# Six passes of graph layers on eight cores: heads divided earlier, three pieces of the last stage's first steps moved, loads reordered and held

## The chip, the cores and the metric

One Trainium2 chip, eight cores, each with its own eighth of the graphs and no exchange between them. The metric is the device time of one execution in microseconds, that of the slowest core, as the median of the runs.

## The reference, cut to what matters

x is (128, 64, 384) in fp32: 128 graphs of 64 tokens; adj is (128, 64, 64) of zeros and ones. Four blocks follow each other, each as x = layernorm(x + block(x, adj)).

```
block 0 (two layers):  u = h h^T / sqrt(D); a = softmax(u); delta = a * adj
                       attn = delta / (sum(delta) + 1e-10)
                       ctx = upper(attn) @ (h Wl + bl) + diag(attn) * (h Ws + bs) + lower(attn) @ (h Wr + br)
                       h = relu(layernorm(ctx) * g + beta)
block 1:  12 heads; scores = q k^T * scale + 2 adj; p = softmax; out = (p v) Wo + bo
block 2:  12 heads; scores = q k^T / sqrt(32) + beta * adj, masked where adj = 0; out = p v
block 3 (two layers):  m_left = h Wleft, m_right = h Wright
                       u = (h m_left^T) * upper(adj) + (h m_right^T) * upper(adj)^T
                       attn = exp(u / sqrt(D)) * adj / (sum + 1e-10)
                       h = relu(layernorm(attn @ (h Wlin + blin)))
```

The layer norms of block 3's layers divide by sigma + 1e-3.

## The kernel before, in words

**Tiles.** A core has 16 graphs, taken as 8 pairs (PAIRS): a pair is a tile of 128 rows (two graphs of 64 tokens) by 384. Every product with a weight matrix is done as three products in fp32r, since each operand is split into a high part (ScalarE's copy, xt_hi, w_hi) and the rest (VectorE's subtraction, xt_lo, w_lo). Feature-major products (`features`, queries and keys) take two pairs at once: 3 output chunks of 9 matmuls of 256 columns; token-major ones are 9 matmuls of 384 columns. All of them have line L526 (the helper `three`).

**Stages.** There are six passes over the 8 pairs, two for each of three stages: DIGCN (block 0, items n = 0 to 15), ATTN (blocks 1 and 2, items 16 to 31), REL (block 3, items 32 to 47). RUN is 16, LAST is 47. `over_steps` runs one list of steps for all engines; each engine has, for each stage, a body that it runs once a step, first DIGCN's, then ATTN's, then REL's. item(k) in a body is the item that entered k steps ago. The stages overlap: ATTN starts 2 steps before DIGCN's last input, REL likewise, so in steps 32 to 35 attention's last items (29 to 31) run beside the first items of REL (32 to 35).

**Order.** All order is written out by hand. Each engine works through its own instructions in order and waits on semaphore counts (the Count classes: `x_ready.upto(n)` is reached when item n is done). The pieces that matter here:

- SP (L419 to L492) issues all loads in one sequence: x(0), the first matrix in three chunks (first_in), x(1), edges(0), edges(1), matrices 1 and 2, x(2), vectors 0 to 2, edges(2) (held until pair 0's delta is done), x(3), the other vectors, beta and biases, x(4), edges(3), x(5) to x(7). In the last stage (L504) a step issues the edges of item(2), then stores the pair that is finished.
- `take_sides` (VectorE, L1299) multiplies the transposed attention of an item with its side masks, for `context` on TensorE (L586 transposes, L609 multiplies). Items 0 and 1 have it in `begin` (L1311), item 2 at the head of the body (L1352) of step 4.
- VectorE's attention body (L1452): `keep_scores` (sum with the mask and maxima, L1410, L1415), `take_lo` of the next input (L1146), for block 1 `largest` (L1421, L1426), then `divide` (L1432, L1440, L1447: reciprocals of the sums, times the mix). TensorE's (L761): transposes of the probabilities (L696), v, `score` (L724), `mix` (L741), transpose of the next input (L560; in block 2's later steps it stands ahead of `score`), a feature-major product, and for block 1 the projection and the transposes of the heads (L757).
- TensorE's last-stage body (L848): `product` (L810, the scores of an item), `features` (L814), the delta's transpose (L586), `value` (lin, one bank for all items), `context` (L613).
- ScalarE's: copies of the probabilities (L996), exponentials (L937, L1005), `take_hi` (L880, L885), `keep_features` (L1091), `keep_lin` (L1084), normalised outputs (`finish`, L920).
- VectorE's last stage: `take_logits` (L1494, L1500), `mask` and `guard` (L1176, L1177, L1192), `take_context` (L1209, L1215, L1220), scale and offset (L1244), `residual` (L1253), statistics of the sum (L1258, L1264); lin of item 47 is kept by VectorE (L1512).
- GpSimd: masks of an item from its edges (L1791, L1794), lin's bias (L1782), `ctx_scale` (L1679, L1684, L1687) and `z_scale` (L1650, L1653, L1656), three one-column operations each.

`xt_hi` and `whole_inputs` have four buffers, so `take_hi(36)` waits for `product(32)`:

```
                if n >= 4:
                    used = (value_ready[2], v_ready, u_ready)[stage_of(n - 4)]
                    act.wait_ge(*used.upto(n - 4))
```

Of the kernel before, what the change touches and what calls it, by code (L numbers as in the profile page):

```python
# [6 lines left out]
def four_graph_layers(nc, x, adj, adj_t, weights, vectors, qk_bias, beta, out):  # L7
# [56 lines left out]
    with ctx:  # L64
# [352 lines left out]
        def _(sp):  # L417
# [54 lines left out]
            load_edges(0)  # L472
            load_edges(1)
            load_matrix(1)
            load_matrix(2)
            load_x(2)
# [27 lines left out]
            def relational(s, item):  # L504
                if item(2) is not None:
                    load_edges(item(2))
                n = item(LAG[REL])
                if n is not None and n // PAIRS == ALL[-1]:
                    sp.wait_ge(*((last_ready, 1) if n == LAST else fin_ready.upto(n)))
                    sp.dma_start(out_t[n % PAIRS], normed[:, n % PAIRS]).then_inc(stored, 16)  # L510
                prefetch(2, s)
# [6 lines left out]
        def _(pe):  # L518
# [171 lines left out]

            def attention_steps():
# [69 lines left out]
                def body(s, item):  # L761
# [5 lines left out]
                    if fill:  # L767
                        transpose_x(next_input(s, item))
                    if item(4) is not None:
# [26 lines left out]
            def relational_steps():  # L796
# [17 lines left out]
                def features(first, m, chunks=range(C)):  # L814
                    if 0 in chunks:
                        pe.wait_ge(*xt_lo_ready.upto(first + 1))
                        if first % PAIRS == 0:
                            weights_split(first // PAIRS, m)

                        if m == 1:  # L820
                            pe.wait_ge(*m_out[0].upto(first + 1))
                        elif m_out[1].has(first - 1):
                            pe.wait_ge(*m_out[1].upto(first - 1))
                        else:
                            pe.wait_ge(*qk_kept[0].upto(first - 1))
                    last = feature_major(TWO_AT[m], first, m, chunks)
                    if C - 1 in chunks:
                        last.then_inc(m_ready[m].sem, 2)

# [18 lines left out]
                def body(s, item):  # L848
# [6 lines left out]
                    if first is not None:  # L855
                        features(first, m)
# [16 lines left out]
        def _(act):  # L873
# [115 lines left out]

            def attention_steps():  # L990
# [56 lines left out]
                def body(s, item):  # L1047
                    if item(5) is not None:
                        keep_probs_t(item(5))
                    if item(5) == RUN:  # L1050
# [19 lines left out]
            def relational_steps():  # L1070
# [8 lines left out]

                def keep_lin(n):  # L1080
                    act.wait_ge(*value_ready[0].upto(n))
                    if ctx_ready.has(n - 2):
                        act.wait_ge(*ctx_ready.upto(n - 2))
                    nc.scalar.activation(lin_values[:, n % 2], bank[:, LIN_BANK, 0:D], ACT.Copy  # L1084
                                         ).then_inc(value_raw[0].sem, 1)
# [25 lines left out]
                def body(s, item):  # L1111
# [12 lines left out]
                    if item(3) is not None:  # L1124
# [10 lines left out]
        def _(dve):  # L1135
# [136 lines left out]
            def digcn_steps():  # L1272
# [38 lines left out]
                def begin(s):  # L1311
# [36 lines left out]
                    else:  # L1348
                        scale_and_offset(0)
                        delta_of(2)  # L1350

                def body(s, item):  # L1352
# [4 lines left out]
                    if whole_n is not None:  # L1357
                        take_sides(whole_n)
# [27 lines left out]
                return body  # L1386

            def attention_steps():
# [63 lines left out]
                def body(s, item):  # L1452
# [7 lines left out]
                    if item(4) is not None:  # L1460
                        keep_scores(item(4))
                    take_lo(next_input(s, item))
                    if item(4) is not None and item(4) // PAIRS == 2:
                        largest(item(4))
                    if item(5) is not None:
                        divide(item(5))
# [19 lines left out]
            def relational_steps():  # L1486
                def take_logits(n):

                    b = n % 2
                    dve.wait_ge(*u_ready.upto(n))  # L1490
                    dve.wait_ge(*umask_ready.upto(n))
                    if logits_ready.has(n - 2):
                        dve.wait_ge(*logits_ready.upto(n - 2))
                    nc.vector.tensor_tensor(masked_u[:, b],  # L1494
                                            bank[:, u_bank(n), 0:2 * N].rearrange("p (m j) -> p m j", m=2),
# [392 lines left out]
```

## Time and profile before

| | |
|---|---|
| median of 3 runs | 377.93 us (377.12 to 378.43) |
| the profiled execution | 378.91 us |
| its span, slowest core (core 1) | 377.2 us |
| spans of the eight cores | 374.6 to 377.2 us |
| TensorE busy | 356.6 us, 95% |
| VectorE, ScalarE, GpSimd busy | 264.9, 210.7, 207.1 us |
| mean DMA rate | 64 GB/s |

Times are from the start of the span. A row of the timeline is: start us, length us, engine, line, operation, output <- input, shape, count, and in brackets the idle time of that engine ahead of it with what ended it. PE is TensorE's matmul, PEld its weight load, DVE VectorE, ACT ScalarE, POOL GpSimd, SPq SP's DMA issue. Lengths of one engine may overlap a little, since a successor starts while its predecessor drains. Many tiles lie in one buffer: graph_work and attn_work hold several.

### The profile page before, as it was taken

How to read it: one execution, taken by the hardware profiler on the slowest of the kernel's cores; microseconds unless marked ns; L12 is line 12 of the kernel's file. 1: busy time of each engine (PE TensorE's matmuls, PEld its weight loads, DVE VectorE, ACT ScalarE, POOL GpSimd, SP SyncE). 2: the span in 40 equal slices, each digit the busy share in tenths (PEclk: the TensorE clock that was granted, in tenths of full speed). 3: DMA queues.
4: the chain of work that ended last, by engine and by line, in shares of the span. 5: the costliest groups of instructions: out<-in, count | busy, mean ns of one | idle time of the engine just before them, and what ended most of it. 6: DMA issues, size and time to landing. Idle time of an engine off the chain costs nothing.

```text
span 377.2 us, 9348 instructions; the slowest of 8 cores (374.6 to 377.2 us)
## 1 busy us (share of the span) xinstructions
PE 356.6 (95%) x3206; PEld 319.7 (85%) x3206; DVE 264.9 (70%) x742; ACT 210.7 (56%) x462; POOL 207.1 (55%) x394
## 2 busy tenths in 40 slices
PE   7898999999999999999999999999899999999970
PEld 4796889898988988999999999998789898898950
DVE  2458779898997976888876785665375574576784
ACT  3554767766665374655466758655464635445340
POOL 7044554637677362444455566676374463556663
PEclk9699999999999999999999999999999999999995
DMA  7970422301202113113121211433121000010101
GB/s 182 232 253 1 113 70 69 109 26 50 69 9 66 28 27 95 27 47 92 26 83 27 89 28 38 104 96 88 20 88 47 12 9 14 9 36 30 57 22 64
DMA packets 21120, 24.05 MB, mean 64 GB/s; under 512 B 11344, under 2 KB 18000, under 8 KB 21072
## 3 DMA queue, kind: packets, MB, share of 16 engines
q1 hardware_dynamic: 21072, 23.44, 22.3%
q8 instruction: 26, 0.43, 0.5%
q14 instruction: 22, 0.18, 0.2%
HBM read 18.62 MB, written 1.57 MB: 54 GB/s over the span
## 4 chain that ended last, share of the span: by engine, by line
PE 88%; DVE 4%; issue 3%; DMA 2%; ACT 1%; POOL 1%; SPq 0%; POOLq 0%; DVEq 0%; ACTq 0%
PE bank L526 62%; PE bank L560 4%; PE bank L724 3%; PE bank L609 3%; PE bank L741 3%; PE bank L810 3%; PE bank L696 2%; PE bank L613 2%; DMA w_raw<-in_weights 2%; PE bank L625 2%; PE bank L586 1%; PE bank L757 1%; POOL zln L1653 0%; ACT attn_work L996 0%; DVE y_b L1244 0%
## 5 line engine op out<-in xcount | busy, mean ns | idle before, releaser
L526 PE MATMUL bank<-w_hi,xt_hi 128*128 128x384 f32 x240 | 87.4, 364 | 1.9 <-DVE w_lo L1161 1.8
L526 PE MATMUL bank<-xt_hi,w_hi 128*128 128x256 f32 x288 | 82.9, 288 | 0.0
L526 PE MATMUL bank<-w_lo,xt_hi 128*128 128x384 f32 x240 | 81.3, 339 | 0.0
L526 PE MATMUL bank<-w_hi,xt_lo 128*128 128x384 f32 x240 | 81.3, 339 | 0.0
L526 PE MATMUL bank<-xt_lo,w_hi 128*128 128x256 f32 x288 | 79.8, 277 | 0.0
L526 PE MATMUL bank<-xt_hi,w_lo 128*128 128x256 f32 x288 | 79.7, 277 | 0.0
L1695 POOL TENSOR_TENSOR attn_work<-attn_work,vec 128x384 f32<-128x384 f32 x32 | 33.1, 1055 | 44.7 <-ACT attn_work L948 44.7
L526 PEld LDWEIGHTS bank<-xt_hi,w_hi 128*128 128x128 f32 x288 | 54.1, 188 | 2.8 <-issue 2.4
L526 PEld LDWEIGHTS bank<-xt_lo,w_hi 128*128 128x128 f32 x288 | 54.1, 188 | 0.0
L526 PEld LDWEIGHTS bank<-xt_hi,w_lo 128*128 128x128 f32 x288 | 54.1, 188 | 0.0
L1146 DVE TENSOR_TENSOR xt_lo<-bank,xt_hi 128x384 fp32r<-128x384 f32 x48 | 26.6, 553 | 35.7 <-ACT whole_inputs L885 23.8
L526 PEld LDWEIGHTS bank<-w_hi,xt_hi 128*128 128x128 f32 x240 | 45.8, 191 | 5.3 <-DVE w_lo L1161 2.2
L526 PEld LDWEIGHTS bank<-w_lo,xt_hi 128*128 128x128 f32 x240 | 45.9, 191 | 0.0
L526 PEld LDWEIGHTS bank<-w_hi,xt_lo 128*128 128x128 f32 x240 | 45.7, 190 | 0.0
L948 ACT ACTIVATE attn_work<-bank 64x384 f32<-64x384 f32 x64 | 31.1, 485 | 12.0 <-PE bank L526 9.9
L1748 POOL TENSOR_TENSOR attn_work<-attn_work,top 128x384 f32<-128x384 f32 x32 | 26.6, 831 | 20.2 <-DVE top L1415 18.1
L880 ACT ACTIVATE xt_hi<-bank 128x384 fp32r<-128x384 f32 x48 | 23.6, 493 | 23.7 <-PE bank L560 21.4
L1782 POOL TENSOR_TENSOR graph_work<-graph_work,vec 128x384 f32<-128x384 f32 x15 | 15.4, 1027 | 30.1 <-ACT graph_work L1084 30.1
L1650 POOL TENSOR_SCALAR zln<-zmv 128x1 f32<-128x1 f32 x32 | 7.6, 239 | 44.1 <-DVE zmv L1264 43.0
L1005 ACT ACTIVATE attn_work<-attn_work 128x384 f32<-128x384 f32 x32 | 16.8, 526 | 21.9 <-POOL attn_work L1748 21.9
L920 ACT ACTIVATE normed<-z,zln 128x384 f32<-128x384 f32 x31 | 22.1, 712 | 11.2 <-POOL zln L1656 11.1
L1154 DVE TENSOR_TENSOR w_lo<-w_raw,w_hi 128x384 fp32r<-128x384 f32 x48 | 26.6, 576 | 0.0
(140 smaller groups left out, 763.3 us busy)
## 6 DMA issues: line engine op xcount, KB each, us to landing
w_raw<-in_weights SPq DMA_DIRECT2D x18, 576.0 KB, 4.0
v_in<-v_kept_tile SPq DMA_DIRECT2D x64, 49.5 KB, 2.0
vec<-in_vectors SPq DMA_DIRECT2D x6, 288.0 KB, 4.3
normed<-in_x SPq DMA_DIRECT2D x8, 192.0 KB, 5.9
edges<-in_adj SPq DMA_DIRECT2D x48, 32.0 KB, 1.7
out<-normed SPq DMA_DIRECT2D x8, 192.0 KB, 1.9
vec<-in_vectors SPq DMA_DIRECT2D x2, 480.0 KB, 5.8
vec<-in_vectors SPq DMA_DIRECT2D x4, 192.0 KB, 5.1
```

The source lines that it names most:

```text
L526: last = nc.tensor.matmul(outp, l(c), r(c), start=(c == 0 and k == 0), stop=(c == C - 1 and k == 2))
L560: last = nc.tensor.transpose(turned(n)[:, c * P:(c + 1) * P], source(n)[:, c * P:(c + 1) * P], ident[:, :])
L609: last = nc.tensor.matmul(bank[halves[g], ctx_bank(n), 0:D], delta2[:, b, halves[g]], values[:, b, g * D:(g + 1) * D], start=True, stop=True)
L880: nc.scalar.activation(xt_hi[:, n % 4].rearrange("p c i -> p (c i)"), turned(n), ACT.Copy).then_inc(xt_hi_ready.sem, 1)
L920: nc.scalar.activation(target(n), z_of(n), ACT.Identity, bias=zln[:, n % 2, 2:3], scale=zln[:, n % 2, 1:2]).then_inc(fin_ready.sem, 1)
L948: last = nc.scalar.activation(values[to, n % 2, g * D:(g + 1) * D], bank[halves[g], side_bank(n, m), 0:D], ACT.Copy)
L1005: nc.scalar.activation(probs[:, 2 * first:2 * end], shifted[:, 2 * first:2 * end], ACT.Exp, scale=SCALE[n // PAIRS]).then_inc(probs_ready[ ...
L1146: nc.vector.tensor_tensor(xt_lo[:, n % 4].rearrange("p c i -> p (c i)"), turned(n), xt_hi[:, n % 4].rearrange("p c i -> p (c i)").bitcast( ...
L1154: nc.vector.tensor_tensor(w_lo[:, w, c], w_raw[:, m % RAW, c], w_hi[:, w, c].bitcast(fp32), ALU.subtract).then_inc(weights_lo, 1)
L1695: nc.gpsimd.tensor_tensor(both, both, vec[:, n // PAIRS % 2, g], ALU.add).then_inc(sides_kept[g].sem, 1)
L1748: nc.gpsimd.tensor_tensor(shifted[:, slots], scores[:, slots], top[:, n % 2, slots].unsqueeze(2).broadcast_to([P, count, N]), ALU.subtract ...
L1782: nc.gpsimd.tensor_tensor(lin_values[:, n % 2], lin_values[:, n % 2], vec[:, n // PAIRS % 2, 0], ALU.add).then_inc(lin_kept.sem, 1)
```

## The change

On SP, matrix 1 is loaded ahead of edges(1), and SP waits until matrix 1 has landed before x(2) and all later loads; the edges of item 47 are loaded in the step of item 46's. On VectorE, `take_sides(2)` comes at the head of step 3; in every attention step `divide` comes directly behind `keep_scores`; the logits of item 32 follow that division in the step in which item 31 is divided; in the last step masks and guards of 46 and 47 come ahead of the scale of 45, and lin of 47 behind the statistics of 45. On TensorE, the first chunk of features(32, 1) comes ahead of score(31). On ScalarE, lin of 32 is copied behind the probabilities of 31. Three functions move out of the last stage's to be visible to attention's, with no change of their text (`take_logits` there becomes `take_rel_logits`).

```diff
@@ sync: the first loads
             load_x(1)
             load_edges(0)
+            load_matrix(1)
             load_edges(1)
-            load_matrix(1)
             load_matrix(2)
+            sp.wait_ge(weights_in[1], 16)
             load_x(2)
@@ sync: relational
-                if item(2) is not None:
+                if item(2) is not None and item(2) != LAST:
                     load_edges(item(2))
+                if item(2) == LAST - 1:
+                    load_edges(LAST)
                 n = item(LAG[REL])
@@ tensor: attention body (features itself is moved up unchanged)
                         transpose_x(next_input(s, item))
+                    if item(4) == 2 * RUN - 1:
+                        features(2 * RUN, 1, (0,))
                     if item(4) is not None:
                         score(item(4))
@@ tensor: relational body
                     if first is not None:
-                        features(first, m)
+                        features(first, m, (1, 2) if (first, m) == (2 * RUN, 1) else range(C))
@@ scalar: attention body (keep_lin itself is moved up unchanged)
                     if item(5) is not None:
                         keep_probs_t(item(5))
+                    if item(5) == 2 * RUN - 1:
+                        keep_lin(2 * RUN)
@@ scalar: relational body
-                    if item(3) is not None:
+                    if item(3) is not None and item(3) != 2 * RUN:
                         keep_lin(item(3))
@@ vector: digcn begin, its last step
                     else:
+                        take_sides(2)
                         scale_and_offset(0)
                         delta_of(2)
@@ vector: digcn body
                     if whole_n is not None:
-                        take_sides(whole_n)
+                        if whole_n > 2:
+                            take_sides(whole_n)
                         layer_begins(0, s - 2)
@@ vector: attention body
                     if item(4) is not None:
                         keep_scores(item(4))
+                    if item(5) is not None:
+                        divide(item(5))
+                    if item(5) == 2 * RUN - 1:
+                        take_rel_logits(2 * RUN)
                     take_lo(next_input(s, item))
                     if item(4) is not None and item(4) // PAIRS == 2:
                         largest(item(4))
-                    if item(5) is not None:
-                        divide(item(5))
@@ vector: relational end, last step
-                        take_logits(LAST - 1)
-                        take_logits(LAST)
-                        scale_and_offset(LAST - 2)
+                        take_rel_logits(LAST - 1)
+                        take_rel_logits(LAST)
                         mask(LAST - 1)
                         guard(LAST - 1)
                         mask(LAST)
                         guard(LAST)
+                        scale_and_offset(LAST - 2)
                         residual(LAST - 2)
-                        keep_lin(LAST)
                         z_statistics(LAST - 2)
                         z_aggregate(LAST - 2)
+                        keep_lin(LAST)
                         ctx_statistics(LAST - 1)
@@ vector: relational body
                     if n is not None:
-                        take_logits(n)
+                        if n != 2 * RUN:
+                            take_rel_logits(n)
                         mask(n)
```

## Rows read from the trace of the kernel before

**Rows 1.** The cores: span and mean granted clock.

```profile
core 0: 374.7 us, clock 0.987
...
core 1: 377.2 us, clock 0.979
```

**Rows 2.** Busy time by stretch, core 1: length, PE, PEld, DVE, ACT, POOL, clock.

```profile
281.00:352.00 71.00, 71.00 (x577) 63.66 (x574) 44.34 (x139) 34.14 (x85) 38.66 (x75) 1.00 0.10 28
```

**Rows 3.** Timeline of core 1, ScalarE's copy of chunk 2.

```profile
9.04 0.52 ACT L914 ACTIVATE w_hi<-w_raw 128x384 fp32r<-128x384 f32 x1 [1.89 <-DMA w_raw<-in_weights]
```

**Rows 4.** Timeline of core 0, the same copy.

```profile
7.42 0.53 ACT L914 ACTIVATE w_hi<-w_raw 128x384 fp32r<-128x384 f32 x1 [0.48 <-DMA w_raw<-in_weights]
```

**Rows 5.** Timeline of core 1, where the first stage's pipeline fills.

```profile
31.26 2.01 POOL L1695 TENSOR_TENSOR attn_work<-attn_work,vec 128x384 f32<-128x384 f32 x2
...
33.42 0.61 DVE L1244 SCALAR_TENSOR_TENSOR y_b<-y,ln,vec 128x384 f32<-128x384 f32 x1
...
34.16 0.29 DVE L1304 TENSOR_TENSOR graph_work<-bank,sides 128x128 f32<-128x128 f32 x1
...
34.50 0.87 PE L609 MATMUL bank<-attn_work,graph_work 128*64 128x384 f32 x4 [1.08 <-DVE graph_work L1304]
```

**Rows 6.** Timeline of core 1, the first heads of attention.

```profile
139.04 0.94 DVE L1421 TENSOR_REDUCE biggest<-attn_work 128x12 f32<-128x768 f32 x1
140.01 1.03 DVE L1426 TENSOR_SCALAR nonzero<-biggest 128x12 f32<-128x12 f32 x1
...
142.03 0.55 PE L757 MATMUL bank<-ident,heads 128*128 128x128 f32 x3 [1.25 <-DVE heads L1447]
```

**Rows 7.** Timeline of core 1, from attention to the last stage.

```profile
255.10 0.81 ACT L1091 ACTIVATE m_kept<-bank 128x768 f32<-128x768 f32 x1 [0.47 <-PE bank L526]
...
256.82 0.89 PE L724 MATMUL bank<-hidden_or_k,q_in 64*64 64x128 f32 x24 [0.83 <-ACT attn_work L996]
...
260.93 0.53 ACT L1005 ACTIVATE attn_work<-attn_work 128x384 f32<-128x384 f32 x1 [0.52 <-POOL attn_work L1748]
...
264.95 0.92 PE L741 MATMUL bank<-v_in,attn_work 128*64 128x66 f32 x24 [0.56 <-ACT attn_work L996]
...
267.54 0.56 DVE L1146 TENSOR_TENSOR xt_lo<-bank,xt_hi 128x384 fp32r<-128x384 f32 x1 [4.37 <-ACT whole_inputs L885]
...
269.06 0.94 DVE L1500 TENSOR_TENSOR graph_work<-graph_work 128x64 f32<-128x64 f32 x1
...
270.87 0.33 PE L586 MATMUL bank<-ident,graph_work 128*128 128x128 f32 x1 [1.06 <-DVE dsum L1177]
```

**Rows 8.** Timeline of core 1, the last steps.

```profile
358.97 0.32 POOL L1791 TENSOR_TENSOR graph_work<-edges,triangle 128x64 f32<-128x64 f32 x1 [1.33 <-DMA edges<-in_adj]
...
364.46 0.56 DVE L1512 TENSOR_TENSOR graph_work<-bank,vec 128x384 f32<-128x384 f32 x1 [0.80 <-PE bank L526]
...
365.80 0.21 POOL L1650 TENSOR_SCALAR zln<-zmv 128x1 f32<-128x1 f32 x1 [1.26 <-DVE zmv L1264]
...
366.20 0.18 DVE L1215 BATCH_NORM_AGGREGATE mv<-stats 128x2 f32<-128x6 f32 x1
...
366.99 0.55 POOL L1679 TENSOR_TENSOR ln<-mv,plus_half 128x1 f32<-128x1 f32 x1
...
368.65 0.62 DVE L1244 SCALAR_TENSOR_TENSOR y_b<-y,ln,vec 128x384 f32<-128x384 f32 x1 [0.57 <-POOL ln L1687]
```

**Rows 9.** Chain of waits, core 1, 27 matmuls of features.

```profile
281.54 3.28 PE bank L526 x27
```

**Rows 10.** Busy time by stretch, core 1, at the start.

```profile
10.00:12.00 2.00, 1.79 (x7) 1.69 (x7) 0.74 (x7) 0.00 (x0) 0.00 (x0) 0.50 1.04 240
```

**Rows 11.** Timeline of core 2: x(2) issued, matrix 1 landed, x(2) landed.

```profile
5.03 0.75 SPq L419 DMA_DIRECT2D normed<-in_x  x1
...
12.67 1.35 ACT L914 ACTIVATE w_hi<-w_raw 128x384 fp32r<-128x384 f32 x3 [0.77 <-DMA w_raw<-in_weights]
...
17.33 0.31 PEld L560 LDWEIGHTS bank<-ident,normed 128*128 128x128 f32 x3 [0.30 <-DMA normed<-in_x]
```

More of the change, by code:

```diff
@@ L689, in digcn_steps, with features @@
                 return body
+            def features(first, m, chunks=range(C)):
+                if 0 in chunks:
+                    pe.wait_ge(*xt_lo_ready.upto(first + 1))
+                    if first % PAIRS == 0:
+                        weights_split(first // PAIRS, m)
+                    if m == 1:
+                        pe.wait_ge(*m_out[0].upto(first + 1))
+                    elif m_out[1].has(first - 1):
+                        pe.wait_ge(*m_out[1].upto(first - 1))
+                    else:
+                        pe.wait_ge(*qk_kept[0].upto(first - 1))
+                last = feature_major(TWO_AT[m], first, m, chunks)
+                if C - 1 in chunks:
+                    last.then_inc(m_ready[m].sem, 2)
             def attention_steps():
@@ L812, in product @@
                     last.then_inc(u_ready.sem, 1)
[L814 to L828, printed above, removed]
                 def end(s):
@@ L988, in digcn_steps, with keep_lin @@
                 return body
+            def keep_lin(n):
+                act.wait_ge(*value_ready[0].upto(n))
+                if ctx_ready.has(n - 2):
+                    act.wait_ge(*ctx_ready.upto(n - 2))
+                nc.scalar.activation(lin_values[:, n % 2], bank[:, LIN_BANK, 0:D], ACT.Copy
+                                     ).then_inc(value_raw[0].sem, 1)
             def attention_steps():
@@ L1078, in take_delta_t @@
                     done.then_inc(delta_parts_ready.sem, 1)
[L1080 to L1085, printed above, removed]
                 def keep_features(first, m):
@@ L1386, in digcn_steps, with take_rel_logits @@
                 return body
+            def take_rel_logits(n):
+                b = n % 2
+                dve.wait_ge(*u_ready.upto(n))
+                dve.wait_ge(*umask_ready.upto(n))
+                if logits_ready.has(n - 2):
+                    dve.wait_ge(*logits_ready.upto(n - 2))
+                nc.vector.tensor_tensor(masked_u[:, b],
+                                        bank[:, u_bank(n), 0:2 * N].rearrange("p (m j) -> p m j", m=2),
+                                        umask[:, b], ALU.mult).then_inc(masked_u_ready.sem, 1)
+                dve.wait_ge(*masked_u_ready.upto(n))
+                if exp_ready.has(n - 2):
+                    dve.wait_ge(*exp_ready.upto(n - 2))
+                nc.vector.tensor_tensor(logits[:, b, 0:N], masked_u[:, b, 0], masked_u[:, b, 1], ALU.add
+                                        ).then_inc(logits_ready.sem, 1)
             def attention_steps():
@@ L1486, in relational_steps @@
             def relational_steps():
[L1487 to L1495, printed above, removed]
-                                            umask[:, b], ALU.mult).then_inc(masked_u_ready.sem, 1)
-                    dve.wait_ge(*masked_u_ready.upto(n))
-                    if exp_ready.has(n - 2):
-                        dve.wait_ge(*exp_ready.upto(n - 2))
-                    nc.vector.tensor_tensor(logits[:, b, 0:N], masked_u[:, b, 0], masked_u[:, b, 1], ALU.add
-                                            ).then_inc(logits_ready.sem, 1)
                 def take_context(n):
@@ L1523, in end @@
                     if s == RUN + 1:
-                        take_logits(LAST - 2)
+                        take_rel_logits(LAST - 2)
                         mask(LAST - 2)
```

## The prediction

> **What bounds the kernel now.** I read the cores first: the time is that of the slowest core, here core 1 at 377.2 us, while core 0 does the same work in 374.7 [rows 1]. Then the busy shares by stretch: between the transitions TensorE has no gap at all, 71.00 of 71.00 us in the last stage [rows 2]. So a change pays only where TensorE stands still, and on the path behind its last matmul. The waits and the timeline name these places: the start, where core 1 gets the third chunk of the first matrix (chunk 2) 1.6 us later than core 0 [rows 3, 4]; the filling of the pipeline, 1.08 us behind the masked transpose of pair 2 [rows 5]; the first heads of attention, 1.25 us [rows 6]; the change from attention to the last stage, 0.83, 0.56 and 1.06 us [rows 7]; and the tail, where GpSimd and VectorE pass small results to and fro [rows 8]. A gap closed ahead of a full stretch comes out at the end in full, since in that stretch all wait for TensorE.
>
> **The parts and their costs.** The sum goes by the profiled execution, 378.91 us: a span of 377.2 and 1.7 around it. The median shown is 377.93, 0.98 less; I subtract from that.
>
> *Sides of pair 2* [rows 5]. No instruction is added; one multiply (0.29 us) moves ahead of a scale, a guard and a diagonal. VectorE is free for it at 33.42, so it ends at 33.71 instead of 34.45. The biases that the same context product needs are done at 31.26+2.01 = 33.27. The product starts at about 33.76 instead of 34.50: **0.74 us**. The three that it is moved past start 0.2 later and are not what TensorE waits for; bounds 0.5 and 0.8.
>
> *Heads divided earlier* [rows 6]. At the first heads VectorE does xt_lo, the largest (0.94), the nonzero test (1.03 here) and only then divides; TensorE waits 1.25 us for the heads. Now the division comes right behind the scores' maxima; the mix that it reads is issued directly behind the scores and done before VectorE's four operations on them are. Largest and test, 1.9 us, drop out from ahead of the heads; xt_lo (0.55) must still come before the transpose, since both use one bank. That leaves no wait, or 0.1 if the odd 1.03 (12 columns, longer than the 768 columns before it) is a stall that strikes whatever stands there: **1.15 us**, bounds 0.3 (such a stall twice) and 1.25. xt_lo comes some 0.8 later in every attention step; its readers are the next step's transpose and the products after it. The other heads gain nothing, since TensorE does not wait for them; GpSimd's sum with the heads gets earlier, which nothing needs.
>
> *The change of stages.* Three edits act together [rows 7, 9].
> First, 9 of the 27 matmuls of features(32, 1) go ahead of score(31). They need the copy of the other features, which ScalarE ends at 255.10+0.81 = 255.91; TensorE is free at 256.82-0.83 = 255.99. Nine take a third of the 3.28 of 27, some 1.1, where it now waits 0.83. The scores come 0.25 later, all behind the features 0.83 earlier. The exponentials of 31, done at 261.46, shift by the same 0.25, and TensorE asks for them over a microsecond later.
> Second, the lin copy (of lin(32)) moves behind the copies of probs_t(31) on ScalarE. mix(31) waited 0.56 for these; they can now follow the transposes at once. I take 0.3, bounds 0 and 0.56, since the copies themselves stay. Behind lin on ScalarE stand a normalisation and xt_hi(36), which has slack: it waits for the product; on GpSimd lin's bias, needed a whole product later.
> Third, VectorE did xt_lo(36), the division, then the logits; it stood idle 4.37 us ahead of xt_lo, whose ScalarE copy waits for the very product that the logits need. Now division and logits (0.28+0.94 here) run while that copy is made. They can end at about 266.9 even with the 0.94, xt_lo and the mask by 268.1, and TensorE comes for the mask's result at 270.87-1.06 = 269.81 less the 1.13 gained above, 268.7. So I take the whole wait of 1.06.
> Together 0.83+0.3+1.06 = **2.2 us**, bounds 1.2 and 2.45. Next in line is the value product, and lin(32) is out of its bank long before it.
>
> *Edges of 47* [rows 8]. Two transfers go ahead of one store on SP instead of behind it; they wait for the masks of 45, which GpSimd makes early in that step. GpSimd's wait of 1.33 us ends, but VectorE is busy with the context of 45 when these masks come, and no wait of TensorE or VectorE names them: alone 0, bounds 0 and 0.1. The store goes out 1 us later; nothing waits for it.
>
> *Tail* [rows 8]. The scale of 45 moves behind masks and guards, lin(47) behind the statistics of 45. VectorE waited 0.80, from 363.66, for lin's product, with the statistics behind it. Now these (0.55+0.18) end at about 364.4. GpSimd, which got them at 365.80 and so began pair 46 at 366.99, is done with 45 by 365.7 and begins 46 at its mean, 366.38. Its three operations end 0.6 sooner, and VectorE's scale of 46 starts when its own centrings end, 368.65-0.57 = 368.08: **0.57 us**; bounds 0 (lin late for the last context by as much) and 0.8 (the masks' earlier end counts too).
>
> *Start* [rows 1, 3, 4, 10, 11]. SP now waits for matrix 1 before it issues x(2), and behind it stand the vectors, edges(2), x(3) and all later loads; edges(1) passes behind matrix 1, and both are wanted at about the same time. What the hold gives is in no row. From below: 0, if these transfers do not compete with chunk 2. From above: core 1 gets core 0's pace, 2.5 us of span, part of it the halved clock (0.50, so 1.2 GHz, in 10 to 12 us) behind its idle stretch. Chunk 2 lands at 9.0 there, and the held transfers, issued from 5.0 on, can take bandwidth only in its last part. Nearer the lower end, I take **0.8 us**. Landings follow the order of issue roughly: on core 2 matrix 1 at 12.67, x(2) at 17.33. The Trainium skill says in "DMA: Bandwidth & Descriptors", Queues, rings and completion order, that each DMA engine consumes the descriptors of a ring in order. By that rule nothing issued later stands before chunk 2, and the sum would be 373.3 instead of 372.5.
>
> Sum: 0.74+1.15+2.2+0.57+0.8 = 5.46. 377.93 less 5.46 is 372.5 us.
>
> **Rivals.**
> *A, the hold gives nothing:* 377.93-4.66 = 373.3. For it: landings in order of issue. Against it: chunk 2 is 1.6 us apart on two cores with the same transfers ahead of it, so something beside them counts. The page named above speaks for this one.
> *B, the hold mends the start:* all cores at core 0's pace, 377.93-4.66-2.5 = 370.8.
> *C, stalls eat part:* the long VectorE instructions (1.03, 0.94) come to stand at their worst places. With the lower bounds of heads and transition, and 0.5 at the start, 0.74+0.3+1.2+0.57+0.5 = 3.3: 374.6.
> *D, the waits reappear:* TensorE does this work earlier and waits as long elsewhere: 377 to 378.
> *E, slower:* the hold delays x(2). It stands before TensorE's transpose of pair 2, which waited 0.30 for it on core 2 already. SP issued it there at 5.0, so its way took 12.3 us. Issued at 12.7 and as long on its way, it would land at 25.0, 7.7 us late; with the low clock after such a gap, some 1 us more: 377.93-4.66+8.7 = 382.0. It decides once x(2) is over 4.7 us late. Against it: most of that way was spent behind the two matrices, and matrix 1 is through by then; x(2) landed 4.7 behind it with matrix 2 between.
>
> **Chances.** Forecast 0.49 (372.5), A 0.18 (373.3), B 0.14 (370.8), C 0.11 (374.6), D 0.04, E 0.04. A measurement of this kernel tells some 0.3% (1.1 us) from no change. Forecast, A, B and C are faster by more, D is within it: faster 0.92, same 0.04, slower 0.04. The range takes in B, A, C and the bounds, 370.6 to 374.9, and leaves out D, E and the fringes.
>
> **What would show it.** Right: no wait of TensorE over 0.2 us before the context of pair 2, the first transpose of heads, score(31) and the delta of 32; mix(31) waiting at most 0.3; GpSimd beginning pair 46 at its mean; chunk 2 nowhere later than 8.3, and no core at half clock. Wrong: those waits there under other names; x(2) named before a transpose; TensorE's idle time unchanged between 34 us and its last matmul; or one core still 2 us behind the others (then A holds for the start).

## The result, and the profile after

The changed kernel took 374.44 us (373.06 to 375.19, 4 runs) against 377.62 of the kernel before (377.12 to 378.43, 4 runs): ratio 0.9897, interval [0.987, 0.9925]. Predicted were 372.5, in a range of 370.6 to 374.9. It is faster by over 0.3%, by 3.2 us where 5.46 were summed up. The same kernel measured once more, later, took 372.82 (4 runs) against 377.59, ratio 0.9877 [0.986, 0.9895]; this is called the repeated run below. Two runs of the experiments, in which a die ran slow, are left out of every number here. The difference between the two measurements is itself a finding, and the first view leads to it.

The cores of the profiled execution, 373.06 us, to be read against [rows 1]:

```profile
core: us from the first to the last instruction, mean granted TensorE clock
core 0: 371.3 us, clock 0.984
core 1: 369.7 us, clock 0.992
...
core 3: 371.2 us, clock 0.990
...
die 0 (median of its cores): 371.0 us, clock 0.989
die 1 (median of its cores): 370.3 us, clock 0.991
```

The quickest core lost 4.9 us (374.6 before, 369.7 now). The slowest, core 0, is only 0.1 behind core 3 here, but its mean clock is the lowest. The waits of TensorE on that core, in total, times, longest:

```profile
PE bank L529 <- DVE w_lo L1168: 1.7, 2, 1.1
PE bank L642 <- DVE y L1321: 1.4, 1, 1.4
PE bank L628 <- ACT graph_work L890: 1.2, 2, 0.9
PE bank L760 <- ACT attn_work L1008: 0.5, 1, 0.5
PE bank L612 <- DVE graph_work L1311: 0.3, 1, 0.3
PE bank L831 <- ACT m_kept L1098: 0.3, 1, 0.3
PE bank L616 <- POOL graph_work L1794: 0.2, 1, 0.2
PE bank L589 <- DVE dsum L1184: 0.2, 1, 0.2
```

The waits for the first heads [rows 6] and ahead of score(31) [rows 7] are gone. Those for the sides (L612) and for the masked transpose (L589) are 0.34 and 0.2, from 1.08 and 1.06; L589 is 0.4 on cores 2 and 3. mix(31) (L760) still waits 0.5. New is L616, the last contexts, waiting for GpSimd's bias of lin: 0.2 here, up to 1.1 on core 7.

The timeline of core 0 at the places of [rows 3] and [rows 5 to 8]:

```profile
8.19 0.52 ACT L919 ACTIVATE w_hi<-w_raw 128x384 fp32r<-128x384 f32 x1 [1.40 <-DMA w_raw<-in_weights]
...
31.60 0.28 DVE L1311 TENSOR_TENSOR graph_work<-bank,sides 128x128 f32<-128x128 f32 x1
...
31.93 0.87 PE L612 MATMUL bank<-attn_work,graph_work 128*64 128x384 f32 x4 [0.34 <-DVE graph_work L1311]
...
136.48 0.83 POOL L1760 TENSOR_TENSOR attn_work<-attn_work,top 128x384 f32<-128x384 f32 x1 [0.22 <-DVE top L1440]
136.57 0.76 DVE L1465 TENSOR_TENSOR hinv<-hinv,nonzero 128x12 f32<-128x12 f32 x1
...
137.37 0.56 DVE L1472 TENSOR_TENSOR heads<-bank,hinv 128x384 f32<-128x384 f32 x1
...
138.53 0.52 PE L776 MATMUL bank<-ident,heads 128*128 128x128 f32 x3
...
260.82 0.92 PE L760 MATMUL bank<-v_in,attn_work 128*64 128x66 f32 x24 [0.51 <-ACT attn_work L1008]
...
262.52 0.28 DVE L1404 TENSOR_TENSOR graph_work<-bank,graph_work 128x128 f32<-128x128 f32 x1
262.84 0.22 DVE L1410 TENSOR_TENSOR graph_work<-graph_work 128x64 f32<-128x64 f32 x1
263.40 0.56 DVE L1153 TENSOR_TENSOR xt_lo<-bank,xt_hi 128x384 fp32r<-128x384 f32 x1 [0.34 <-ACT whole_inputs L890]
...
265.51 0.27 PE L589 MATMUL bank<-ident,graph_work 128*128 128x128 f32 x1
...
357.76 1.22 POOL L1794 TENSOR_TENSOR graph_work<-graph_work,vec 128x384 f32<-128x384 f32 x1
...
367.24 0.21 POOL L1662 TENSOR_SCALAR zln<-zmv 128x1 f32<-128x1 f32 x1
...
368.14 0.48 DVE L1276 TENSOR_SCALAR normed<-whole_inputs,zmv,zln 128x384 f32<-128x384 f32 x1 [1.58 <-POOL zln L1665]
```

The reader is to see four things. The heads are ready at 137.93 and TensorE comes for them at 138.53: no wait, with 0.6 to spare. The logits of 32 (L1404, L1410) stand ahead of xt_lo (L1153), which had 4.37 of idle time before it and now has 0.34. The copy of chunk 2, forecast nowhere later than 8.3, stands at 8.19 here (7.4 and 9.0 in [rows 4] and [rows 3]). And the kernel ends behind VectorE's wait of 1.58 us for GpSimd, as it did before the change (1.57 on core 1). Of the signs that the prediction named for the tail, GpSimd beginning pair 46 at its mean is there: it begins at 360.98, 0.15 behind the end of that mean.

Busy time by stretch on core 0 (length, PE, PEld, DVE, ACT, POOL, clock, DMA share, GB/s):

```profile
12.00:14.00 2.00, 2.00 (x13) 1.88 (x10) 1.05 (x9) 1.58 (x6) 0.00 (x0) 0.50 1.09 192
...
281.00:352.00 71.00, 71.00 (x574) 63.13 (x573) 44.47 (x138) 34.09 (x84) 40.33 (x78) 1.00 0.07 19
```

Against [rows 2] nothing changed in the last stage: no gap. And this core ran at half clock, 0.50 or 1.2 GHz, at 12 to 14 us, although its chunk 2 came within the forecast. The other seven cores show 1.00 from 8 to 18 us; of the kernel before, four of eight (cores 1, 3, 5 and 7) had a stretch at half clock there. The prediction wanted no core at half clock: that is the step that missed.

### The profile page after: what moved, and what is told of

It is laid out like the page before. It is cut to its first block, busy times and chain, and to the rows that moved or that the text cites. A ratio compares the mean times of both kernels' runs of the same rounds, so it can differ in the third digit from the quotient of the medians.

```text
span 371.3 us, 9348 instructions; the slowest of 8 cores (369.7 to 371.3 us)
## 1 busy us (share of the span) xinstructions
PE 354.3 (95%) x3206; PEld 318.7 (86%) x3206; DVE 269.0 (72%) x742; ACT 210.3 (57%) x462; POOL 206.8 (56%) x394
## 3 DMA queue, kind: packets, MB, share of 16 engines
HBM read 18.62 MB, written 1.57 MB: 54 GB/s over the span
## 4 chain that ended last, share of the span: by engine, by line
PE 86%; DVE 4%; POOL 3%; issue 3%; DMA 2%; ACT 1%; SPq 0%; POOLq 0%; DVEq 0%; ACTq 0%
PE bank L529 61%; PE bank L563 4%; PE bank L760 4%; PE bank L743 4%; PE bank L612 3%; PE bank L715 3%; PE bank L831 3%; PE bank L616 3%; DMA w_raw<-in_weights 2%; PE bank L628 1%; PE bank L589 1%; PE bank L776 1%; DVE stats L1216 1%; POOL attn_work L1707 1%; DMA edges<-in_adj 0%
## 5 line engine op out<-in xcount | busy, mean ns | idle before, releaser
L1153 DVE TENSOR_TENSOR xt_lo<-bank,xt_hi 128x384 fp32r<-128x384 f32 x48 | 26.5, 552 | 31.1 <-ACT whole_inputs L890 19.7
L1760 POOL TENSOR_TENSOR attn_work<-attn_work,top 128x384 f32<-128x384 f32 x32 | 26.6, 831 | 19.4 <-DVE top L1440 17.3
```

The source lines that it names most:

```text
L1153: nc.vector.tensor_tensor(xt_lo[:, n % 4].rearrange("p c i -> p (c i)"), turned(n), xt_hi[:, n % 4].rearrange("p c i -> p (c i)").bitcast( ...
L1760: nc.gpsimd.tensor_tensor(shifted[:, slots], scores[:, slots], top[:, n % 2, slots].unsqueeze(2).broadcast_to([P, count, N]), ALU.subtract ...
```

## The experiments

Many effects here are tenths of a us, and the time of a run is that of its slowest core. So I compare the median over all cores of all runs of a kernel, less the same median of the kernel before on the same chip. For the changed kernel that is 370.20 less 374.60, -4.40 [-4.9, -4.1]. The intervals are 95%, resampled from the cores. "Late core" means over 1.5 us behind the median core of its run.

| kernel | us, median | median core | less before | against the changed kernel | slowest core | late cores |
|---|---|---|---|---|---|---|
| changed, again | 372.82 | 370.20 | -4.40 | | 371.05 | 1 of 32 |
| no hold | 372.93 | 370.15 | -4.25 | +0.15 [-0.35, 0.65] | 371.20 | 3 of 48 |
| heads back | 374.04 | 371.40 | -3.00 | +1.40 [0.95, 1.9] | 372.30 | 1 of 48 |
| stages back | 374.77 | 372.00 | -2.40 | +2.00 [1.55, 2.5] | 373.05 | 2 of 48 |
| tail back | 373.35 | 370.90 | -3.50 | +0.90 [0.5, 1.4] | 371.65 | 1 of 48 |
| sides back | 372.83 | 370.60 | -4.00 | +0.40 [-0.1, 1.0] | 371.10 | 0 of 32 |
| lin copy back | 373.23 | 370.30 | -4.30 | +0.10 [-0.45, 0.65] | 371.50 | 3 of 40 |
| edges back | 373.05 | 370.10 | -4.50 | -0.10 [-0.5, 0.5] | 371.30 | 2 of 48 |
| filled | 373.08 | 370.30 | -4.30 | +0.10 [-0.5, 0.7] | 371.40 | 1 of 40 |
| chunk 2 late | 375.44 | 371.75 | -2.85 | +1.55 [0.8, 2.8] | 373.70 | 10 of 40 |
| late, filled | 373.72 | 371.25 | -3.35 | +1.05 [0.5, 1.6] | 372.00 | 0 of 40 |
| last two on VectorE | 372.15 | 369.50 | -5.10 | -0.70 [-1.15, -0.15] | 370.40 | 1 of 32 |

The repeated run is the changed kernel again. By the prediction's terms its median core was expected near 370.1, or near 369.4 if the hold brought 0.8; it is 370.20.

**No hold.**

```diff
-            load_matrix(1)
             load_edges(1)
+            load_matrix(1)
             load_matrix(2)
-            sp.wait_ge(weights_in[1], 16)
             load_x(2)
```

> The changed kernel without its edits at the start: SP does not wait for matrix 1 ahead of x(2), and edges(1) goes out ahead of matrix 1 again. Theory of the prediction (the hold brings 0.8 us): the time is about 0.8 us above the changed kernel's, a core's third chunk lands at 9.0 us in some runs, cores 2 to 3 us behind the others come up again more often and by more than in the changed kernel. Rival A (the hold gives nothing): the median core's span and the slowest core's both stay within 0.3 us of the changed kernel's (about 370.7 and 372.7 us), and a core that begins late comes up in either. The sides, the heads, the change of stages and the tail are untouched, so TensorE's idle time after 34 us should not change.

+0.15 us, with zero well inside and 0.8 outside: rival A. ScalarE's copy of chunk 2 starts at 7.2 to 7.8 us on seven cores without the hold, and at 7.2 to 8.4 on six with it, in the repeated run; on the others the timeline runs the copies together. In these two profiles, taking later transfers out of its way did not bring the chunk earlier. Late cores come either way. One difference in TensorE's waits for transfers is there: without the hold core 3 waits 0.5 us for an x, and with it no core of either profile does.

**Heads back.** For all pairs but 31 the division stands behind the largest and the nonzero test again.

```diff
-                    if item(5) is not None:
+                    if item(5) == 2 * RUN - 1:
                         divide(item(5))
...
+                    if item(5) is not None and item(5) != 2 * RUN - 1:
+                        divide(item(5))
```

> The changed kernel with the division into heads behind the largest and the nonzero test again, except for pair 31, whose place belongs to the change of stages. The prediction (the edit is worth 1.15 us): TensorE waits about 1.2 us for the first heads near 141 us, and the median core's span grows by 1.0 to 1.25 us. Rival (the wait was covered by something else, such as the copy of xt_hi or xt_lo): it grows by under 0.5 us.

The wait is back: 1.25 on this core, 1.2 to 1.3 on all eight. Timelines of core 2, GpSimd, VectorE, TensorE:

```profile
136.39 1.01 POOL L1774 TENSOR_TENSOR y<-normed,vec 128x384 f32<-128x384 f32 x1
...
136.40 1.03 DVE L1451 TENSOR_SCALAR nonzero<-biggest 128x12 f32<-128x12 f32 x1
...
138.42 0.55 PE L776 MATMUL bank<-ident,heads 128*128 128x128 f32 x3 [1.25 <-DVE heads L1472]
```

The median core lost 1.40 us, in agreement with the term of 1.15 within its interval. Why 12 columns take 1.03 us is in the last section.

**Stages back.** The three edits of the change of stages together.

```diff
-                    if item(4) == 2 * RUN - 1:
-                        features(2 * RUN, 1, (0,))
...
-                    if item(5) == 2 * RUN - 1:
-                        keep_lin(2 * RUN)
...
-                    if item(5) == 2 * RUN - 1:
-                        take_rel_logits(2 * RUN)
```

(and what each leaves out, put back in its old place)

> The changed kernel with the three edits of the change of stages undone: all 27 matmuls of features(32) in one piece behind score(31), the copy of lin(32) behind xt_hi, the logits of 32 behind xt_lo. The prediction (2.2 us, bounds 1.2 and 2.45): TensorE waits about 0.83 ahead of score(31) and 1.06 ahead of the delta of 32 again, and the median core's span grows by about 2.2 us. What the profile of the changed kernel shows (mix(31) still waits 0.5, the delta 0.2 to 0.4) speaks for less: 0.83 plus 0.7 to 0.85, about 1.6 us. Rival (the waits only change place): under 0.8 us.

TensorE's waits on core 5:

```profile
PE bank L589 <- DVE dsum L1180: 1.1, 2, 1.0
...
PE bank L743 <- ACT attn_work L1006: 0.8, 1, 0.8
PE bank L760 <- ACT attn_work L1006: 0.6, 1, 0.6
```

L743 is score(31) at 0.8, L589 the masked transpose at 1.0: both back as before. +2.00 us holds the 2.2 and the 1.6 of the waits alike; it excludes that the waits only change place.

**Lin copy back**, the only one of the three undone alone.

```diff
-                    if item(5) == 2 * RUN - 1:
-                        keep_lin(2 * RUN)
...
-                    if item(3) is not None and item(3) != 2 * RUN:
+                    if item(3) is not None:
```

> The changed kernel with the copy of lin(32) behind xt_hi on ScalarE again, the other two edits of the change of stages kept. The prediction took 0.3 us for it. Its profile shows mix(31) waiting 0.5 us as before the change, so the rival says: nothing, within 0.15 us of the changed kernel's median core.

+0.10, and L760 waits 0.56 in its profile, the wait of the kernel before, beside 0.51 in the changed kernel's. So the lin copy was worth 0.05 us of wait, and the rival holds as far as this can be resolved. The wait is named for a copy of probabilities (L1008); that nothing but the two copies themselves makes it is the likely reading, and no run separated it.

**Tail back.** VectorE's old order, the early edges kept.

```diff
+                        scale_and_offset(LAST - 2)
                         mask(LAST - 1)
...
-                        scale_and_offset(LAST - 2)
                         residual(LAST - 2)
+                        keep_lin(LAST)
                         z_statistics(LAST - 2)
                         z_aggregate(LAST - 2)
-                        keep_lin(LAST)
```

> The changed kernel with the old order of VectorE at the tail: the scale of 45 ahead of the masks of 46 and 47, lin(47) ahead of the statistics of 45. The prediction (0.57 us, bounds 0 and 0.8): VectorE waits again for lin's product with the statistics behind it, GpSimd begins the scale of 46 late, and the median core's span grows by about 0.6 us. The profile of the changed kernel shows a new wait of TensorE for GpSimd's bias of lin ahead of the last contexts (0.2 to 1.1 us); if the new order of masks and guards brought that, it goes away here and the span grows by less than 0.3 us.

+0.90, more than the term. Timelines of core 3, VectorE and TensorE:

```profile
355.39 0.62 DVE L1251 SCALAR_TENSOR_TENSOR y_b<-y,ln,vec 128x384 f32<-128x384 f32 x1 [0.79 <-POOL ln L1699]
...
356.06 0.22 DVE L1184 CUSTOM_DVE_ANT_0 graph_work<-graph_work,edges 128x64 f32<-128x64 f32 x1
...
356.35 0.33 PE L589 MATMUL bank<-ident,graph_work 128*128 128x128 f32 x1 [0.58 <-DVE dsum L1184]
```

VectorE waits 0.79 for GpSimd's scale of 45, the mask of 46 stands behind it, and TensorE waits 0.58 for that mask. A second wait of the masked transposes, of 0.6 to 0.7, is there on five of this kernel's eight cores, and on no core of the kernel before. So undoing the edit here costs more than making it brought; which of the other edits opens that second wait, no run separated. What it brought can be read between two landmarks, from the start of the last 24 matmuls of u to the start of the last normalisation: 14.87 to 14.98 us on the eight cores before, mean 14.91, and 14.28 to 14.95 in the changed kernel's repeated run, mean 14.61. The tail edit was worth **0.3 us**. On two of these eight cores L616 waits only 0.18, and there the landmarks are 14.28 apart, 0.63 less than before: the term of 0.57 came whole. The rest is the new wait of L616, up to 0.84. It belongs to the new order of VectorE: with the old order it is 0.16 at most, and with the edges loaded late but the new order kept (next experiment) it is 0.18 to 0.78.

**Edges back.** The edges of 47 one step later, the new order kept.

```diff
-                if item(2) is not None and item(2) != LAST:
+                if item(2) is not None:
                     load_edges(item(2))
-                if item(2) == LAST - 1:
-                    load_edges(LAST)
```

> The changed kernel with the edges of 47 loaded one step later again, the new order of VectorE at the tail kept. The prediction put this edit at nothing (bounds 0 and 0.1 us), the order at 0.57. The run with the old order had its median core 0.7 us above the changed kernel's (370.9 against 370.2), more than 0.57. Rival: GpSimd, which made the masks of 47 some 3 us earlier in the changed kernel (354.1 instead of 357.2 us on core 3) and so had the small operations of 44 and 45 behind it in time, needs the early edges for that; then TensorE's wait for the bias of lin grows and the median core's span rises by 0.3 to 1 us.

-0.10: nothing, as predicted. The rival is wrong: GpSimd makes the last of the masks at 353.1 on core 3 with the loads late, at 353.9 in the repeated run with them early.

**Sides back.**

```diff
                     else:
-                        take_sides(2)
                         scale_and_offset(0)
...
-                        if whole_n > 2:
-                            take_sides(whole_n)
+                        take_sides(whole_n)
```

> The changed kernel with the multiply by the sides of pair 2 behind the scale, the guard and the diagonal again. The prediction (0.74 us, bounds 0.5 and 0.8): TensorE waits 1.1 us instead of 0.34 before the context of pair 2, and the median core's span grows by 0.7 us. Rival: the ramp is set by what comes behind it (the first own products and sides), and the span grows by under 0.3 us.

The wait returns as forecast; timeline of core 4:

```profile
31.27 0.87 PE L612 MATMUL bank<-attn_work,graph_work 128*64 128x384 f32 x4 [1.09 <-DVE graph_work L1311]
```

1.09 less 0.34 is 0.75 us of wait. The span shows +0.40 [-0.1, 1.0], which holds 0.75 but doesn't exclude zero. The wait is shown, its whole arrival at the end is not.

**Filled.** Two short idle products of TensorE: one of 128 columns ahead of the wait for chunk 2, one of 192 in the wait ahead of the second own product.

```diff
+                    if splits == 0 and c == C - 1:
+                        nc.tensor.matmul(bank[:, 4, 0:P], y[:, 0, 0:P], y[:, 0, 0:P], start=True, stop=True)
                     if splits is not None:
                         pe.wait_ge(weights_lo, splits + c + 1)
...
                         transpose_delta(0)
+                        short_idle(192)
                         own_product(1)
```

> The changed kernel with two more idle products of TensorE into an unused bank: one of 128 columns ahead of its wait for chunk 2, one of 192 columns in the wait of 0.85 us ahead of the second own product. Theory: the cores that come in late are those whose TensorE stood idle until its clock fell to half (in the changed kernel's profile core 0 alone, 0.50 at 12 to 14 us; the median core shows 1.00). With the gaps filled the clock stays at 1.00 on all cores, no core comes in over 1.5 us behind the others, and the slowest core's span falls from 372.7 towards 371.5; the median core loses up to 0.3 us to the first of the two products. Rival (late cores come from late transfers alone): late cores as often and as late as in the changed kernel.

Inconclusive: one late core of 40, too few beside 1 of 32, though none of the 40 had a mean clock under 0.987. That one late core had 0.988. So late cores had to be made on purpose.

**Chunk 2 late, and late with the gaps filled.** Chunk 2 is issued behind x(1) and edges(0). The second kernel adds the idle products, the first of them now with 384 columns.

```diff
-            for c in range(C):
+            for c in range(C - 1):
                 sp.dma_start(w_raw[:, 0, c], weights[0][:, c]).then_inc(first_in[c], 16)
             load_x(1)
             load_edges(0)
+            sp.dma_start(w_raw[:, 0, C - 1], weights[0][:, C - 1]).then_inc(first_in[C - 1], 16)
```

> The changed kernel with chunk 2 of the first matrix issued behind x(1) and edges(0) instead of ahead of them, so that it is late on every core. Theory: it lands 1 to 2 us later, TensorE stands idle before it, its clock falls to half behind that on most cores as it did on core 1 of the kernel before, and the spans grow by more than the wait itself: by 2 to 4 us, on all cores. Rival (a late core is late by its transfer alone): the clock stays at 1.00 and the spans grow by the 1 to 2 us of the transfer, or less.

> The same late chunk 2, with an idle product of 384 columns of TensorE ahead of the wait for it and one of 192 columns in the wait ahead of the second own product. Theory: the clock stays at 1.00 and the spans fall below those of the run beside it without the products by what half clock costs, 1 to 2 us. Rival: no gain, or a loss, since the products themselves take time.

Busy time by stretch, core 4, chunk 2 late:

```profile
8.00:10.00 2.00, 0.79 (x3) 0.47 (x3) 0.44 (x2) 0.85 (x3) 1.55 (x8) 1.00 0.89 272
10.00:12.00 2.00, 1.72 (x7) 1.39 (x7) 0.81 (x7) 0.01 (x1) 0.00 (x0) 0.67 0.45 175
12.00:14.00 2.00, 1.25 (x14) 0.97 (x14) 0.98 (x3) 1.71 (x4) 0.00 (x0) 0.50 0.82 157
14.00:16.00 2.00, 2.00 (x7) 2.00 (x8) 1.46 (x10) 1.68 (x5) 0.00 (x0) 0.50 0.93 203
```

The same stretches and core, late and filled:

```profile
8.00:10.00 2.00, 1.59 (x8) 0.97 (x7) 1.14 (x7) 0.85 (x3) 1.54 (x8) 1.00 0.99 308
10.00:12.00 2.00, 1.48 (x20) 1.08 (x18) 0.81 (x2) 1.40 (x4) 0.00 (x0) 1.00 0.50 161
12.00:14.00 2.00, 1.92 (x13) 1.52 (x9) 1.38 (x11) 1.92 (x6) 0.00 (x0) 1.00 1.08 254
14.00:16.00 2.00, 1.90 (x11) 1.86 (x12) 0.98 (x3) 1.94 (x6) 0.00 (x0) 1.00 0.65 134
```

With chunk 2 late, TensorE stands idle for 1.21 of 2 us at 8 to 10, its clock falls in the stretch behind, and at 14 to 16 it is busy all the time with 7 matmuls where the filled kernel does 11 in 1.90. Over all runs 19 of 40 cores had a mean clock under 0.987, and 1 of 40 with the gaps filled. The slowest core fell by 1.7 us (373.70 to 372.00), no core was late, and the kernel took 373.72 instead of 375.44. The chunk itself came no earlier: ScalarE's copy of it starts at 7.6 to 9.4 us in the profile of the late kernel and at 8.3 to 9.2 in that of the filled one. So for cores made late on purpose the theory holds: all ten late ones had a mean clock of 0.984 or less, and it is the idle time of TensorE around the late chunk that brings this about, since filling it took them away.

It does not explain every late core. Of the 19 late cores in all other runs of changed kernels ten had a mean clock under 0.987, and three had 0.990 to 0.992; in the profiled executions no core with a stretch at half clock in its first 20 us had a mean above 0.988. What made those three late, no run shows. (The mean is a coarse count: of 13 such cores ten are under 0.987 and three at 0.988, and no other of the 112 profiled cores is under 0.987.) My size for the late kernel, 2 to 4 us on all cores, was right for about half of the cores only.

**Last two on VectorE**, drawn from the profile after: the last normalisation of pair 46 on VectorE instead of ScalarE. There it takes mean and scale as they are and needs no shift, so GpSimd's third operation for 46 falls away.

```diff
-                    sp.wait_ge(*((last_ready, 1) if n == LAST else fin_ready.upto(n)))
+                    sp.wait_ge(*((last_ready, n - LAST + 2) if n >= LAST - 1 else fin_ready.upto(n)))
...
-                        finish(LAST - 1)
...
+                        finish_last(LAST - 1)
                         finish_last(LAST)
...
+                if n >= LAST - 1:
+                    return
                 pool.wait_ge(*zln_scale.upto(n))
```

> The changed kernel with one more edit at the tail: the last normalisation of pair 46 by VectorE, right ahead of that of 47, instead of by ScalarE; it needs no shift, so GpSimd's third operation for 46 goes away and its first for 47 starts 0.35 us earlier. By the profile of the changed kernel VectorE waits 1.58 us for GpSimd there, and this operation of 0.27 us with its gap stands in the chain: the span falls by 0.3 us to about 369.9 at the median core. Rival: the store of 46, issued behind it, or the end of the kernel takes it back, and nothing changes.

Timelines of core 5, GpSimd and VectorE:

```profile
366.35 0.55 POOL L1665 TENSOR_TENSOR zln<-zln,minus_half 128x1 f32<-128x1 f32 x1
366.88 0.21 POOL L1662 TENSOR_SCALAR zln<-zmv 128x1 f32<-128x1 f32 x1
...
366.94 0.48 DVE L1275 TENSOR_SCALAR normed<-z,zmv,zln 128x384 f32<-128x384 f32 x1 [0.26 <-POOL zln L1665]
...
367.88 0.48 DVE L1275 TENSOR_SCALAR normed<-whole_inputs,zmv,zln 128x384 f32<-128x384 f32 x1 [0.46 <-POOL zln L1665]
```

From the last contexts (359.24 on this core) to the last normalisation it is 8.64 us on every core, and 9.00 to 9.03 in the changed kernel. That is 0.37 us, where 0.35 was forecast for GpSimd and 0.3 for the span. The median core went down by 0.70 [0.15, 1.15]: more than the 0.37 that the chain shows, with 0.37 inside the interval. Ratio to before 0.9868 [0.9851, 0.9886] beside 0.9877 [0.986, 0.9895] for the changed kernel: the time of the slowest core cannot tell the two apart, the median core can. It has the lowest median core of this study.

## Why the prediction came out as it did

The direction, the range and most terms held. **The step that failed is the one headed Start**: the hold was put at 0.8 us, "nearer the lower end" of 0 to 2.5. The text itself said that what the hold gives is in no row. It measured 0.15 [-0.35, 0.65] on the median core, and the half clock, which the text wanted on no core, is still there. Mean clocks under 0.987 were counted on 11 of 248 cores of the kernel before and on 16 of 360 cores of kernels with the hold. That is rival A, and the sentence in the text, one core still 2 us behind means that A holds, came true: in the four runs of the first measurement the slowest core stood 0.55, 2.75, 2.05 and 2.35 us behind the median core of its run. The rule that speaks for A stands in the Trainium skill, "DMA: Bandwidth & Descriptors", Queues, rings and completion order: the descriptors of a ring are consumed in order. Its consequence agrees with chunk 2 at 7.2 to 7.8 us without the hold, no later than with it. The evidence I set against it, 1.6 us between two cores with the same transfers ahead, showed only that something beside the order varies; it did not show that the transfers behind were it. What does vary there stays open: no run separated it.

I also overlooked what decides about the metric. A rare late core sets the time, so a term on the median core and a term on the slowest are two different things. In the first measurement three of four runs had a late core, in the second one of four. The slowest cores differ by 1.65 us between the two (372.70 and 371.05), the median cores by 0.45 (370.65 and 370.20): that is most of the difference between 374.44 and 372.82. It is the same kernel, with the hold, both times.

Term by term:
- *Sides, 0.74*: the wait fell by 0.74 (1.08 to 0.34). I expected the product at once and forecast no wait over 0.2; 0.34 stayed. On the span 0.40 [-0.1, 1.0].
- *Heads, 1.15*: 1.40 [0.95, 1.9]. The wait of 1.25 went entirely, even though the odd long instruction did strike what was moved there (0.76 us, L1465), as the bound had allowed for. Right.
- *Change of stages, 2.2*: 2.00 [1.55, 2.5]. Within it the 0.83 of score(31) came whole, of the 1.06 of the masked transpose 0.7 to 0.85 came (0.2 to 0.4 stayed), and the 0.3 for the lin copy did not: 0.10 [-0.45, 0.65], mix(31) still waiting 0.5 where at most 0.3 was forecast.
- *Edges of 47, 0*: right.
- *Tail, 0.57*: mis-sized. 0.3 us from the last u to the last normalisation. The step did not ask what TensorE waits for there next: GpSimd's bias of lin (L616), 0.2 to 1.1 us, which shows 0.2 at most before and comes with the new order.
- *Start, 0.8*: about nothing.

So 5.46 less 0.8 for the start, 0.3 for the tail and some 0.2 for lin would have been 4.2 against 4.40 measured on the median core; this sum is made after the fact. The time of the first measurement lies 1.9 above the forecast, 0.8 of it the hold; the rest is the tail, lin and the late cores, in shares which four runs don't settle. That the repeated run, 372.82, stands within 0.3 us of the forecast is partly luck: it fell by 4.8 us and not by 5.46, from a kernel before that was 0.3 lower than the one in the sum, and only one of its four runs had a late core. Rival C gave 374.6, near the time, but for a wrong reason: heads and change of stages did not come down to their lower bounds. D and E did not happen: TensorE's waits did not grow elsewhere by more than that of L616, and x(2) is named before no transpose.

## What to carry to other kernels

Cost an edit on the median core, and ask separately what makes one core of eight late, since that core is the time; several runs of all cores, pooled, gave intervals of some 0.5 us to either side here, while one late core moved the time of a run by some 2 us. A hold of later transfers needs a row that shows the earlier one delayed by them; two cores that differ are no such row. Where TensorE has to wait for a transfer at the start, try giving it something to multiply: with the chunk made late this took 1.7 us off the slowest core and 0.5 off the median core (371.75 to 371.25). With the chunk on time nothing was resolved (+0.10 [-0.5, 0.7]).

## What the runs showed of the hardware

**A short VectorE instruction can last as long as a GpSimd instruction beside it.** The odd durations that the prediction called stalls end within 0.1 us of one, the 1.03 of [rows 6] at 141.04 and the 0.94 of [rows 7] at 270.00, where GpSimd operations end at 141.01 and 269.92. In the heads-back run the nonzero test of 12 columns runs from 136.40 to 137.43, GpSimd's addition from 136.39 to 137.40. In the changed kernel the product of 12 columns (L1465) runs from 136.57 to 137.33, GpSimd's subtraction (L1760) from 136.48 to 137.31; the same instruction took 0.17 us in the heads-back run. A VectorE instruction with one of its two inputs in a bank of TensorE was not held: xt_lo took 0.56 at 263.40, while a GpSimd addition began at 263.30 and took 1.01. The Trainium skill describes it in "SBUF — State Buffer", Who interferes with whom: the two engines share one pair of ports, taken exclusively for a whole instruction, if the VectorE instruction runs in a two-port mode or has two SBUF inputs while the GpSimd one reads SBUF; the second to be issued waits. The rows agree with that.

**Half clock outlasts its cause.** On core 4 of the late kernel TensorE stood idle for 1.33 us ahead of chunk 2, up to 10.28, and the clock was still at 0.50 from 14 to 16 us, with TensorE busy all the 2.00 us. On the changed kernel's core 0 an idle stretch of 1.13 us ahead of chunk 2 and one of 0.85 behind it came before the fall; on core 4 of the repeated run chunk 2 was copied later still (8.42 against 8.19 us), with 0.65 of idle time ahead of its product, and the clock stayed at 1.00. Nor does the length of these gaps decide alone: in the late kernel core 0 was idle for 1.05 and 0.85 us and stayed at 1.00, core 2 for 1.04 and 0.85 and fell to 0.54 at 12 to 14 us. What tells the two apart, no run shows. A late chunk brought the half clock to about half of the cores, not to all.
